# Small attention on eight cores: regrouping the weighting pairs of a step, with units, copies and normalising placed anew

## The diff under test

Two of a step's four weighting pairs (the third and the fourth) run in the next step, where before only the fourth did. The step's pairs stand in two groups: v2 alone, then v3, w0 and w1 in a row. On TensorE the second score pair comes behind v2, and the third and fourth unit stand directly behind the second (in image 1's step 0 with the last output projection of image 0 between). ScalarE copies the sums behind the third exponential. VectorE does the first unit, the projection's remainder and the staged output between the first and the second part of normalising. The order of the banks over the units is the same (0 1 0 1 0 2 0 1).

```diff
--- before.py
+++ after.py
@@ -77,9 +77,9 @@
 ROW_AFTER = (9, 9)
 FIRST_AT = {4: 1, 5: 1, 6: 2, 7: 4}
 
-PE_STEP0 = "o u0 s0 s1 v u1 u0 s2 w0 u1 u0 w1 r1 u2 s3 u0 u1 p w2"
-ACT_STEP0 = "t e0 e1 h e2 r e3 y"
-DVE_STEP0 = "n0 n1 y u o n2 u u u u u u u"
+PE_STEP0 = "u0 s0 v2 s1 u1 u0 o u1 s2 v3 w0 w1 u0 r1 u2 s3 u0 u1 p"
+ACT_STEP0 = "t e0 e1 e2 h r e3 y"
+DVE_STEP0 = "n0 u y o n1 n2 u u u u u u u"
 
 
 ONE_BANK = sum(FIRST_AT[c] for c in FIRST_AT if c < NCH - 1)
@@ -851,7 +851,7 @@
                     elif kind == "w":
                         weigh_pair(b, 0, c, c % 2, arg)
                     elif kind == "v" and c:
-                        weigh_pair(b, 0, c - 1, 1 - c % 2, PAIRS[0] - 1)
+                        weigh_pair(b, 0, c - 1, 1 - c % 2, arg)
                     elif kind == "u" and n < NCH * TILES[0]:
                         unit0(b, n, c)
                         n += 1
@@ -1110,7 +1110,9 @@
             for b in range(B):
                 for c in range(NCH):
                     attend0(b, c)
-                weigh_pair(b, 0, NCH - 1, 1, PAIRS[0] - 1)
+                for token in PE_STEP0.split():
+                    if token[0] == "v":
+                        weigh_pair(b, 0, NCH - 1, 1, int(token[1:]))
 
                 conv1(b, 0)
```

## The program it belongs to

```python
# x: (16, 64, 64, 64); s = 4096 queries, s4 = 1024 keys per image
theta = einsum('oc,bchw->bohw', w_theta, x).reshape(b, 8, s)
phi = maxpool2(einsum('oc,bchw->bohw', w_phi, x)).reshape(b, 8, s4)
g = maxpool2(einsum('oc,bchw->bohw', w_g, x)).reshape(b, 32, s4)
beta = softmax(einsum('bcs,bct->bst', theta, phi), axis=-1)
o = einsum('bct,bst->bcs', g, beta).reshape(b, 32, h, w)
x = gamma * einsum('oc,bchw->bohw', w_o, o) + x
# layer 1 (not touched): conv3x3 + bn + relu, position attention over 4096 keys,
# channel attention, conv3x3 + bn + relu of both branches, sum, 1x1 output
```

## Baseline

| | |
|---|---|
| median of 2 runs | 894.37 us (894.35 to 894.38) |
| the profiled execution | 894.96 us, span 893.2 us |
| cores, span | 889.6 to 893.2 us |
| granted TensorE clock, mean of a core | 0.970 to 0.975 |
| PE / PEld busy | 839.7 / 385.4 us (94% / 43%) |
| DVE / ACT / POOL busy | 658.9 / 529.7 / 527.2 us |
| chain that ended last, by engine | PE 74%, DVE 16%, ACT 5%, issue 3% |

### Profiler output for the unedited kernel

How to read it: one execution, slowest core, us unless ns; L and a number is a source line. 1 busy time by engine, 2 the same in 40 slices (tenths; PEclk the granted TensorE clock), 3 DMA queues, 4 the chain that set the end, 5 groups by cost and what they waited for, 6 DMA issues and landing times.

```text
span 893.2 us, 15551 instructions; the slowest of 8 cores (889.6 to 893.2 us)
## 1 busy us (share of the span) xinstructions
PE 839.7 (94%) x6100; PEld 385.4 (43%) x6100; DVE 658.9 (74%) x1190; ACT 529.7 (59%) x880; POOL 527.2 (59%) x321
## 2 busy tenths in 40 slices
PE   5899999899999999989989999998999999999997
PEld 2344465443333333334654445654433333333364
DVE  8678555788898889746676874577888889885542
ACT  6377633366676667664645774334776667667532
POOL 7522333289989999963310323344989898998400
PEclk9699999889999999999998999997999999999998
DMA  5000010000000000000000000000000000000001
GB/s 112 0 1 1 1 24 1 1 1 2 1 1 2 14 1 2 1 1 12 17 19 13 1 1 0 1 1 1 2 1 2 1 2 2 1 1 2 1 12 35
DMA packets 3448, 6.62 MB, mean 7 GB/s; under 512 B 1200, under 2 KB 1456, under 8 KB 3376
## 3 DMA queue, kind: packets, MB, share of 16 engines
q1 hardware_dynamic: 3152, 5.60, 2.7%
q10 hardware_dynamic: 224, 0.04, 0.0%
HBM read 3.54 MB, written 2.10 MB: 6 GB/s over the span
## 4 chain that ended last, share of the span: by engine, by line
PE 74%; DVE 16%; ACT 5%; issue 3%; POOL 1%; DMA 0%; ACTq 0%; DVEq 0%
PE work L656 30%; PE acc L656 28%; PE ring L656 16%; DVE mx L1476 7%; ACT probs L1237 3%; DVE mx L1532 2%; DVE mx_cols L1492 1%; DVE y_pad L1602 1%; DVE c_pad L1605 1%; DVE keys L1747 1%; PE acc L990 1%; DMA wi<-in_w_in 0%; DVE pooled L1739 0%; DVE pooled L1511 0%; ACT coarse L1157 0%
## 5 line engine op out<-in xcount | busy, mean ns | idle before, releaser
L1237 ACT ACTIVATE probs<-work 128x512 f32<-128x512 f32 x512 | 282.6, 597 | 136.4 <-PE work L656 128.1
L656 PE MATMUL acc<-probs,pt_ct 64*64 64x512 f32 x2048 | 291.4, 603 | 12.6 <-ACT probs L1237 11.7
L1476 DVE TENSOR_REDUCE mx<-ring 128x1 f32<-128x512 f32 x368 | 240.1, 680 | 67.3 <-PE ring L656 65.6
L605 POOL TENSOR_TENSOR duos<-probs 128x1024 f32<-128x1024 f32 x90 | 211.8, 2353 | 66.0 <-ACT probs L1237 50.1
L656 PE MATMUL work<-x_in,keys 64*64 64x512 bf16 x1024 | 164.3, 386 | 2.7 <-ACT probs L1237 1.3
L656 PE MATMUL ring<-keys,x_in 64*64 64x512 bf16 (+1 forms) x672 | 135.1, 398 | 2.5 <-DVE keys L1795 1.1
L1476 DVE TENSOR_REDUCE mx<-work 128x1 f32<-128x512 f32 x144 | 97.7, 678 | 14.1 <-PE work L656 13.5
L656 PEld LDWEIGHTS acc<-probs,pt_ct 64*64 64x64 f32 x2048 | 82.3, 133 | 46.8 <-ACT probs L1237 36.9
L656 PEld LDWEIGHTS work<-x_in,keys 64*64 64x64 bf16 x1024 | 58.0, 107 | 101.3 <-ACT probs L1237 47.5
L1532 DVE TENSOR_REDUCE mx<-ring 128x1 f32<-128x512 f32 x116 | 76.2, 687 | 18.2 <-PE ring L656 17.4
L656 PE MATMUL work<-y_pad,w 128*128 128x512 f32 x288 | 85.6, 432 | 2.2 <-DVE y_pad L1585 2.2
(11 more groups left out here) (179 smaller groups left out, 1089.4 us busy)
## 6 DMA issues: line engine op xcount, KB each, us to landing
x_in<-in_x SPq DMA_DIRECT2D x8, 256.0 KB, 4.3
out<-quads SPq DMA_DIRECT2D x16, 128.0 KB, 2.3
pc<-in_w_c SPq DMA_DIRECT2D x1, 576.0 KB, 5.5
pc<-in_w_c2p SPq DMA_DIRECT2D x1, 288.0 KB, 6.1
pc<-in_w_c2c SPq DMA_DIRECT2D x1, 288.0 KB, 6.6
idn<-in_ident SPq DMA_DIRECT2D x1, 64.0 KB, 6.0
wi<-in_w_in ACTq DMA_DIRECT2D x1, 32.0 KB, 4.4
proj_v<-in_w_v SPq DMA_DIRECT2D x2, 16.0 KB, 4.7
```

What stands on the lines that cost most here:

```text
L605: nc.gpsimd.tensor_tensor(duos[:, :, :], *halves, ALU.add).then_inc(duo_ready, 1)
L656: return nc.tensor.matmul(o, a, r, start=start, stop=stop)
L1237: nc.scalar.activation(probs[:, t % 8, :], score_bank(c, t), ACT.Exp).then_inc(exp_done, 1)
L1476: v.tensor_reduce(mx[:, par, lt, kc:kc + 1], bank, AX.X, ALU.max).then_inc(max_done, 1)
```

## On the chip

Slower: a run takes 1.7% more time than it did.

The changed kernel takes 909.56 us (median of 9 runs) against 894.38 us (median of 8): 1.0169 times as long, 95% interval 1.0158 to 1.0180. That is 15.2 us more. The profiled execution has a span of 907.4 us on its slowest core.

A forecast was written before the change was run, and what follows sets the result against it. PE's order was taken to set the time. The step terms summed to 4.8 us an image, 9.6 in all, plus signal delay at each wait: +11 us, so 905 us, range 898 to 912.

The forecast's parts named there:

- The two waits: Small attention, full step: PE waits about 0.75 us before the fourth unit and 0.78 before the first, for reused ring banks.
- PE's order sets the time in a full step: Small attention before the change: a full step lasts 8.80 us, with PE busy for all of it.
- Grouping saves 0.70 us of PE time a step: Weighting pairs on PE: four groups become two, each removed group saving 0.35 us (0.15 pair start, 0.20 return from weighting).
- Plain full steps, +0.83 us: Steps 1, 2, 3 and 5: waits of 1.53 us less 0.70 saved, 3.3 us an image.
- the delays: At each wait on a ring bank: some 0.1 us of signal delay, added to the sum.
- Step 0, +0.4 us: Step 0 of the small attention: only the fourth unit's wait applies, +0.4 us an image.
- Step 4, +1.6 us: Step 4: DVE's split of 1.4 us now stands between the first and second unit, about +1.6 us an image.
- Step 6, +0.2: Step 6 of the small attention: slower by 0.2 us an image.
- step 7, -0.7: Step 7, without units: faster by 0.7 us an image.
- The strongest way to the other side: Waits hardly show and PE keeps its 0.70 us in 14 steps: about 884 us; no chance of its own given.

## Review

### Why the prediction was right, and where its sizes were off

The forecast was 905 us, in a range of 898 to 912, within 2% of before; the kernel takes 909.56 us, 1.7% more. The main cause is the one that it named: in TensorE's new order two ring banks are wanted again 0.47 us after the start of the matmul that fills them, where it was 1.58 and 2.13 us before, while VectorE gives a bank back only about 1.3 us after that start. The fourth unit of a step and, across the border, the first unit each make PE idle for 0.64 us. In the changed trace a full step lasts 9.95 us in place of 8.80. With the score pairs moved between the units, all else as changed, the kernel took 901.0 us and the full step 9.29 us; with the border's wait filled too, and normalising moved behind the fourth unit, 896.7 us and 8.65 us; with VectorE's maximum cut to half its columns, from 0.65 to 0.38 us, the full step fell by 0.57 us, twice the cut, while in the kernel before it stayed at 8.80.

The number came out in the range although the forecast of +11 us is over a quarter short of +15.2. The two waits were sized well; most of what is missing lies in step 0 and step 7, and a miss the other way in step 6 hides a part of it.

Point by point:

- **PE's order sets the time in a full step of the kernel before.** Right: halving VectorE's maxima there left 8.80 us.
- **The two waits, 0.75 and 0.78 us a step, plus some 0.1 us of signal delay at each.** Right: the distances grew from 0.47 us to 1.27 and 1.33, which is 0.80 and 0.86. The start of a pair of unit matmuls to the end of its first maximum, plus 0.14 us of issue until PE starts again, gives them. (The forecast's 0.53 and 0.65 us add up to 1.18 and not to its 1.23; the 0.65 is the spacing of two maxima in a row, and one takes 0.70 from start to end.) The Trainium skill, "TensorE: Matmul & The Clock Gate", section "Single matmul latency", puts a single warm bf16 matmul of the full array with N columns at (398 + N)/2.4 ns. For 512 columns an estimate by that page is 0.38 us. The trace has 0.44 to 0.53 us from a matmul's start to VectorE's, for operands of another type and with the signal to the other engine in it.
- **Grouping saves 0.70 us of PE time a step.** Too much. The group of three takes 2.73 us and the lone pair 1.01, 3.74 against four times 1.01: 0.30 saved, as forecast. But the step without its two lengthened distances is 9.95 - 1.66 = 8.29 us, so that the whole saving is 0.51: of the 0.40 that two fewer returns from weighting were to give, 0.21 came. Most of the rest went to the starts after the two waits: the matmul there is followed 0.31 us later, not 0.23, which is 0.08 us each. A step with one such wait bears that out: with the score pairs spread between the units, step 1 took 9.08 us, and without its one lengthened distance of 0.86 that is 8.22, 0.07 less than 8.29. That a change between pairs of 128x64 weights and 128x128 weights costs PE time at all agrees with the Trainium skill, "TensorEngine Tiling (Array Packing)", section "Key Properties": changing the tiling mode drains TensorE. What this case shows is the cost, the lone pair's 1.01 us against 0.86 for one that follows another.
- **Plain full steps, +0.83 us and the delays.** The sum of the two points above: 1.66 - 0.51 = +1.15 us measured, in steps 1, 2, 3 and 5 of each image, 9.3 us in all. This is the largest part of the 15.2.
- **Step 0, +0.4 us.** The step whose size was missed most: +1.85 us in image 0 and +1.83 in image 1 between the profiled cores, each the slowest of its run; +0.6 and +2.4 on the mean of the eight cores. In image 0 the fourth unit waits 0.45 us, in a stretch at half TensorE clock. On three cores, the slowest among them, the clock comes back 2 to 3 us later than in the profile before. On the slowest the group of two pairs held PE from 39.37 to 42.98 us, 3.61 us, where two pairs at full clock take 1.87. On the other five the clock is back by 38.6 us, and the step takes 12.07 to 12.47. With the score pairs spread and so without that wait, the step took 12.39 us on the slowest core, less than the 12.90 of the kernel before. In image 1 the last output projection of image 0, which used to stand ahead of the step's first unit, now stands ahead of the fourth; a unit's wait of 0.87 us that it covered shows, and the fourth unit, behind VectorE's staging of that output, waits 1.55 us. The forecast had left both out.
- **Step 4, +1.6 us.** Right: +1.48. VectorE's 1.4 us remainder and the last parts of normalising now stand ahead of the second unit's maximum; PE's wait for the fourth unit is 1.55 us. The forecast named the remainder alone. With normalising moved behind the fourth unit and the remainder left in place, that wait was 0.65 us, as in a full step, and the step 0.90 us shorter: it takes both to hold the maximum up.
- **Step 6, +0.2, and step 7, -0.7.** Wrong signs: -0.34 and, up to the convolution, +0.26. In step 6 PE no longer waits 0.19 us for the row and the groups save theirs. In step 7, which has no units, two of the pairs already stood together before, so one group fewer and not two was to be had; and the pair that used to cover the row's way through ScalarE (0.58 us and the signals) is gone: four score matmuls in a row take 1.49 us there to the next start, where four took 1.13 before. The convolution behind it also waits for VectorE's remainder 1.27 us instead of 1.10.
- **ScalarE's copies and VectorE's normalising.** Not in the sum, except for the remainder in step 4. For the full steps and for the kernel's time that was right: with these two orders alone in the kernel before, the full step stayed at 8.80 us and the ratio was 1.0005 (0.9993 to 1.0016). Steps 4, 6 and 7 did grow, by 1.2 us an image on every core, and in step 7 nearly all of the 0.59 us was a longer wait of the convolution for the remainder (1.66 us against 1.10). How much of this is in the changed kernel, where TensorE's order differs, no run separates.

The strongest way to the other side, that the waits hardly show and 884 us come out, did not happen: PE has no slack in a full step, so each wait is paid in full.

What stays open: how step 7's +0.26 us divides between TensorE's order and the other two, and whether the wait in image 0's step 0 is what delays the clock on three cores.

### What to carry to other kernels

Work that stands between two uses of the same bank is not overhead that a regrouping can remove for nothing: it hides the bank's turnaround, here about 1.3 us from a matmul's start through VectorE's maximum. Before pairs are pulled together to save switching, lay out for each bank the distance from its filling to its next use in the engine's new order and hold it against that turnaround; a distance that falls from 1.58 or 2.13 us to 0.47 costs 0.8 us, more than the 0.35 that a removed group was to give. If grouping is wanted, put other independent work (here the score pairs) between the units, and check what that makes wait instead. And look at all cores, not only at the slowest: with ScalarE's and VectorE's orders alone, every core lost 1.2 us an image in steps 4, 6 and 7, and the kernel's time did not show it.

### What the runs showed of the hardware that was not expected

A wait of 0.45 us at half clock had no visible price on some cores, and on others went with a step that was at least 1.5 us longer than on any core without the wait. In image 0's step 0 the granted clock is 0.50, which is 1.2 GHz of the 2.4, in all kernels at first. Slices of 1 us of the kernel before, then of the changed kernel's core 3 (length, PE, PEld, DVE, ACT, POOL busy, clock, DMA):

```profile
40.00:41.00 1.00, 1.00 (x4) 0.30 (x2) 0.00 (x0) 0.00 (x0) 0.00 (x0) 0.77 0.00 0
```

```profile
43.00:44.00 1.00, 1.00 (x8) 0.81 (x7) 0.21 (x1) 0.00 (x0) 0.00 (x0) 0.70 0.00 0
```

In the profile before, PE worked without a wait from 34.47 us on and the clock was back in the slice at 40. On core 3 after, with PE idle for 0.45 us up to 37.82, it came back only in the slice at 43. Core 6 had the same idle, up to 37.68, and its clock rose in the slice from 37 to 38 (0.72 there, 1.00 behind it).

Over all cores, with slices of 0.2 us:

| | cores | clock back at, us | step 0, us |
|---|---|---|---|
| no such wait (before; score pairs spread; both waits filled; ScalarE's and VectorE's orders alone) | 32 | 36.8 to 40.6 | 11.23 to 12.97 |
| with the wait (changed kernel; only normalising moved) | 9 of 16 | 36.8 to 38.6 | 12.06 to 12.47 |
| | 7 of 16 | 42.2 to 43.6 | 14.48 to 14.75 |

With the wait the clock came back by 38.6 us or only from 42.2 on; without it, it was never later than 40.6. So the wait alone does not decide: nine cores had it, and their step 0 is no longer than that of cores without it. That on the other seven the wait is what delayed the clock is read from this pattern and not shown, as no run put a wait there by itself.
